# Attention with two fp16 parts per query and key, two heads on the two halves of the partitions, and the mask added within the maximum

**Trace summary.** One profiled execution on the slowest core, in us unless ns is written; L12 is line 12 of the kernel. 1 busy time (PEld: TensorE's weight loads), 2 busy tenths in 40 slices (PEclk: granted clock), 3 DMA queues, 4 the chain that ended last, 5 costly groups with the idle time before them and its releaser, 6 DMA issues.

```text
span 1452.4 us, 22245 instructions
## 1 busy us (share of the span) xinstructions
PE 1055.4 (73%) x6985; PEld 637.1 (44%) x6985; DVE 1017.7 (70%) x1986; ACT 863.0 (59%) x1340; POOL 505.0 (35%) x601
## 2 busy tenths in 40 slices
PE   4679888788989898566543766528786888871996
PEld 2334444454545454343112444314444665650664
DVE  0566565666575682469786899846988799985785
ACT  1116454444444456253574998816787899992797
POOL 7103231313231333488740000056641643204760
PEclk9759998989899999776665999869998999995999
DMA  4982646636372801663221455468551644314452
GB/s 65 171 106 62 85 80 82 114 57 106 70 115 47 125 11 47 178 158 113 99 86 44 132 195 193 138 220 271 177 162 40 186 148 147 102 60 148 139 170 73
DMA packets 144544, 171.42 MB, mean 118 GB/s; under 512 B 33928, under 2 KB 120355, under 8 KB 144302
## 3 DMA queue, kind: packets, MB, share of 16 engines
q1 hardware_dynamic: 127024, 116.33, 35.4%
q0 software_dynamic: 17408, 53.64, 12.2%
HBM read 100.25 MB, written 69.41 MB: 117 GB/s over the span
## 4 chain that ended last, share of the span: by engine, by line
DVE 20%; ACT 14%; PE 12%; issue 6%; POOL 3%; DMA 3%; SPq 1%; ACTq 0%; POOLq 0%; DVEq 0%
PE exp_ps L2137 3%; ACT ct L1536 2%; ACT ct L1547 2%; DVE state L1962 2%; DVE rb L1878 2%; DVE rb L1876 2%; ACT L1548 2%; ACT e_xT L1460 1%; PE exp_ps L2115 1%; DMA rs_dram<-rb 1%; DVE ct L1854 1%; POOL xg L1393 1%; ACT ct L1525 1%; DVE rb L1896 1%; POOL xg L1426 1%
## 5 line engine op out<-in xcount | busy, mean ns | idle before, releaser
L543 ACT ACTIVATE probs<-att_ps 128x512 f32<-128x512 f32 x320 | 175.8, 609 | 168.0 <-PE att_ps L783 167.1
L605 DVE TENSOR_REDUCE neg_max<-att_ps 128x1 f32<-128x512 f32 (+3 forms) x448 | 217.1, 532 | 70.7 <-PE att_ps L774 68.8
L773 PE MATMUL att_ps<-k_stack,q_stack 96*128 96x512 bf16 (+3 forms) x512 | 162.1, 358 | 67.6 <-DVE neg_max L605 33.4
L1393 POOL DMA_INDIRECT xg<-rs_dram,pos x64 | 75.1, 1174 | 237.5 <-DMA rs_dram<-rb 208.6
L2115 PE MATMUL exp_ps<-e_ident,state 128*128 128x128 f32 x400 | 63.3, 311 | 104.8 <-DVE state L1962 34.9
L2137 PE MATMUL exp_ps<-w_top,h_hl 128*128 (+2 forms) x280 | 83.9, 362 | 67.2 <-issue 32.1
L783 PE MATMUL att_ps<-q_stack,k_stack 98*128 98x512 bf16 (+3 forms) x512 | 126.2, 321 | 8.7 <-DMA q_stack<-max_parts 6.5
L774 PE MATMUL att_ps<-mask_q,identb 128*128 128x128 bf16 x512 | 125.8, 251 | 0.0
L2254 PE MATMUL exp_ps<-e_xT,w 128*128 128x128 f16 x432 | 102.5, 239 | 31.1 <-DVE e_xT L1669 28.4
L773 PEld LDWEIGHTS att_ps<-k_stack,q_stack 96*128 96x128 bf16 x512 | 54.5, 109 | 139.7 <-DVE neg_max L605 92.7
L450 POOL TENSOR_TENSOR wait_carrier<-wait_carrier 128x1 f32<-128x1 f32 x64 | 12.3, 193 | 291.8 <-ACT probs L543 291.8
(11 more groups left out here) (292 smaller groups left out, 2803.3 us busy)
## 6 DMA issues: line engine op xcount, KB each, us to landing
rs_dram<-rb SPq DMA_DIRECT2D x18, 1024.0 KB, 4.6
parts_dram<-parts SPq DMA_DIRECT2D x48, 256.0 KB, 2.6
q_stack<-parts_dram SPq DMA_DIRECT2D x96, 128.0 KB, 5.9
k_stack<-parts_dram SPq DMA_DIRECT2D x96, 128.0 KB, 8.8
xg<-xs_dram SPq DMA_DIRECT2D x72, 130.0 KB, 2.1
rs_dram<-rb SPq DMA_DIRECT2D x18, 512.0 KB, 2.9
xv_dram<-state SPq DMA_DIRECT2D x16, 512.0 KB, 4.3
x_in<-in_L_attn_encodings SPq DMA_DIRECT2D x8, 512.0 KB, 9.7
```

Source lines behind the costliest of these rows:

```text
L543: nc.scalar.activation(probs[:, pair % 4, u, :], src, ACT.Exp).then_inc(free, 1)
L605: return v.tensor_reduce(out, scores, AX.X, ALU.max, negate=True)
L773: t_.matmul(out, stationary, moving, start=True, stop=False)
```

**Starting point.**

| | before |
|---|---|
| median of 3 runs | 1452.84 us (1450.12 to 1456.79) |
| span of the profiled execution | 1452.4 us |
| PE busy in the span | 1055.4 us (73%) |
| DVE busy | 1017.7 us (70%) |
| ACT busy | 863.0 us (59%) |
| POOL busy | 505.0 us (35%) |
| mean granted TensorE clock | 0.859 of full speed |

**Computes.**

```python
def _L0_attn_ref(encodings, attn_W, attn_b, out_W, out_b):
    H = 16; HS = D // H                                   # D = 256, HS = 16
    qkv = encodings @ attn_W + attn_b
    qkv = qkv.reshape(b, n, H, 3 * HS).transpose(0, 2, 1, 3)
    q, k, v = jnp.split(qkv, 3, axis=-1)
    scores = jnp.einsum('bhki,bhqi->bhkq', k, q) / math.sqrt(HS)
    mask = jnp.arange(n)[:, None] <= jnp.arange(n)[None, :]
    scores = jnp.where(mask, scores, jnp.float32(NEG_INF))
    prob = jax.nn.softmax(scores, axis=2)
    combined = jnp.einsum('bhkq,bhkl->bhql', prob, v)
    out = combined.transpose(0, 2, 1, 3).reshape(b, n, d)
    return out @ out_W + out_b

x = _layernorm(x + _L0_attn_ref(x, ...))
x = _layernorm(x + _L0_ffn_ref(x, ...))                   # the experts: untouched
```

**Change tried.** Queries and keys are split into two fp16 parts, three products of parts are kept (48 rows), and even and odd heads stand at partitions 0 and 64 of the stacks, with the matmuls of two such heads issued one behind the other to two PSUM banks. The two rows of the maxima are held scaled by 1/64, against key rows of 64. By query, the mask is no longer added by a matmul: VectorE reads the scores and the mask in one instruction that adds and takes the maximum, one for each block, from three banks in turn. The exponentials are taken from units of two banks at once (20 instructions of 1024 columns a sequence in place of 40 of 512). ScalarE now copies both halves of the turned x and of the turned heads, and the values; the values' bias is folded into the output's bias once. VectorE no longer takes part in the split in the steady loop; GpSimd makes the low part. Weights come in with their columns as they lie in DRAM and are sorted by VectorE. All eight sequences are written out (no loop of the engines), and the order of the work is laid out in 20 waves a sequence, each with one key unit and one by-query wave four ahead.

```diff
-STACK = 6 * HS
+PAIRS = HEADS // 2
+HALF = P // 2
+STACK = 3 * HS
...
-Q_PARTS = (0, 0, 0, 1, 1, 2)
-K_PARTS = (0, 1, 2, 0, 1, 0)
+Q_PARTS = (0, 0, 1)
+K_PARTS = (0, 1, 0)
...
-        MAIN, MAXIMA, OUTPUTS, TURNED = 4, 4, 6, 7
+        MAIN, MAXIMA, MAX_BANKS, OUTPUTS = 2, 4, 3, 7
...
+        KEYS = QUADS_OF_HEADS * WAVES
+        LEAD = 4
+
+        AT_TURN2, AT_OUT3, AT_V, AT_TURN3, AT_X, AT_Q, AT_OUT0, AT_A = 1, 2, 3, 4, 5, 7, 8, 8
+        AT_K, AT_TURN0, AT_O, AT_OUT1, AT_TURN1, AT_MAX, AT_OUT2 = 10, 11, 11, 13, 15, 16, 18
...
+        def unit(i):
+            return ps[:, 2 * i:2 * i + 2, :]
...
             for c in range(KC):
-                for t in range(2):
-                    sp.dma_start(wqk[:, c, t, :].rearrange("p (h d) -> p h d", d=HS),
-                                 w_cols[t, c]).then_inc(weights_in, 16)
-                sp.dma_start(wv[:, c, :].rearrange("p (h d) -> p h d", d=HS), w_cols[2, c]).then_inc(weights_in, 16)
+                sp.dma_start(w_all[:, c, :], attn_W[c * P:(c + 1) * P, :]).then_inc(w_in, 16)
...
                     for j, part in enumerate(rows):
-                        sp.dma_start(stack[j * HS:(j + 1) * HS, heads, :],
-                                     parts_dram[s, half, part, m].rearrange("(h i) n -> i h n", i=HS)
-                                     ).then_inc(stack_full[p][m], 16)
+                        src = parts_dram[s, half, part, m].rearrange("(r a i) n -> a i r n", a=2, i=HS)
+                        for a in range(2):
+                            row = a * HALF + j * HS
+                            sp.dma_start(stack[row:row + HS, pairs, :], src[a]).then_inc(stack_full[p][m], 16)
...
-                g.tensor_tensor(parts[:, 2, s, :], qk32[:, s, :], parts[:, 1, s, :],
+                g.tensor_tensor(parts[:, 1, m, :], qk32[:, m, :], parts[:, 0, m, :],
                                 ALU.subtract).then_inc(parts_ready, 1)
...
-                    for u in range(BLOCKS):
-                        src, free = filled(st, f"e{pair}{u}")
-                        nc.scalar.activation(probs[:, pair % 4, u, :], src, ACT.Exp).then_inc(free, 1)
...
+            def exps(b, k):
+                src, free = filled(b, f"e{k}")
+                quad, wave = divmod(k, WAVES)
+                nc.scalar.activation(probs[:, quad % 2, 2 * wave:2 * wave + 2, :], src, ACT.Exp).then_inc(free, 1)
...
-            def row_max(out, scores):
-                return v.tensor_reduce(out, scores, AX.X, ALU.max, negate=True)
...
+            def block_max(s, a, pair, i, bank, cols):
+                n = (i + 1) * P
+                at = (a * PAIRS + pair) * NT + i
+                return v.tensor_tensor_reduce(masked[:, bank, cols], ps[:, MAXIMA + bank, cols], mask_q[:, TOK - n:], 1.0, LOWEST, ALU.add,
+                                              ALU.max, row_max[:, s % 2, at:at + 1])
...
-            def scores(out, stationary, moving, mask, at):
-
-                t_.matmul(out, stationary, moving, start=True, stop=False)
-                return t_.matmul(out[:, at:at + P], identb[:], mask, start=False, stop=True)
...
+            def by_query(s, a, pair, i, out):
+
+                return t_.matmul(out, stacked(q_stack, s, a, STACK, pair, slice(i * P, (i + 1) * P)),
+                                 stacked(k_stack, s, a, STACK, pair, slice(0, (i + 1) * P)), start=True, stop=True)
+
+            def by_key(s, a, pair, i, out):
+
+                return t_.matmul(out, stacked(k_stack, s, a, STACK + 2, pair, slice(i * P, (i + 1) * P)),
+                                 stacked(q_stack, s, a, STACK + 2, pair, slice(i * P, TOK)), start=True, stop=True)
...
+                for pr, i, cols in blocks:
+                    for a in range(2):
+                        last = by_key(b, a, pr, i, dst[:, a, cols])
+                last.then_inc(done, 1)
...
+            for wave in range(KEYS):
+                maxima(0, wave)
+            turn_maxima(0)
+            for wave in range(LEAD):
+                maxima(1, wave)
+            for b in range(SEQS):
+                for k in range(KEYS):
+                    keys(b, k)
+                    if b + 1 < SEQS and k == AT_MAX:
                         turn_maxima(b + 1)
...
+                    if max_wave(b, k):
+                        maxima(*max_wave(b, k))
...
```

More of the change, by code:

```diff
@@ L251, in attention @@
[L251 to L263, removed]
@@ new lines, in attention, with spot, max_spot, max_uses @@
+        ORDER += [(SEQS - 1, "a"), (SEQS - 1, "o")]
+        NTH = {key: n for n, key in enumerate(ORDER)}
+        def spot(s, name):
+            n = NTH[s, name]
+            return n % MAIN, n // MAIN
+        def max_spot(s, wave, a):
+            n = 2 * (KEYS * s + wave) + a
+            return n % MAX_BANKS, n // MAX_BANKS
+        def max_uses(s, bank):
+            n = 2 * KEYS * s
+            return n // MAX_BANKS + (n % MAX_BANKS > bank)
+        def max_wave(b, k):
+            s, wave = (b + 1, k + LEAD) if k + LEAD < KEYS else (b + 2, k + LEAD - KEYS)
+            return (s, wave) if s < SEQS else None
@@ L276, in attention @@
         normed_out = normed_dram.rearrange("s (t p) d -> s p t d", p=P)
[L278 to L290, removed]
@@ new lines, in _ @@
+            pool.wait_ge(bias_o_ok, 1)
+            residual(0)
+            residual(1)
+            for b in range(SEQS):
+                for quad in range(QUADS_OF_HEADS):
+                    mask_first(b, quad)
+                    if quad == 1 and b + 2 < SEQS:
+                        low_parts(b + 2, 0)
+                    if quad == 2 and b + 2 < SEQS:
+                        low_parts(b + 2, 1)
+                    mask_rest(b, quad)
+                    if quad == 2 and 1 <= b < SEQS - 1:
+                        residual(b + 1)
@@ L519, in maxima, with take_values @@
-            def maxima(s, p, nth):
-                pass
+                    nc.scalar.activation(qk32[:, m, :], src[:, c, :], ACT.Identity, bias=bias_qk[:, m:m + 1], scale=scale)
+                    last = nc.scalar.activation(parts[:, 0, m, :], src[:, c, :], ACT.Identity,
+                                                bias=bias_qk[:, m:m + 1], scale=scale)
+                last.then_inc(free, 1)
+            def take_values(s):
+                src, free = filled(s, "v")
+                if s < 2:
+                    act.wait_ge(values_set, 4)
+                nc.scalar.copy(values[s % 2][:, :, :, 0:HS].rearrange("p t h d -> p (t h) d"),
+                               src.rearrange("p a (x d) -> p (a x) d", d=HS)).then_inc(free, 1)
@@ L558, in _, with turn_attn @@
-            sequences(act, front, maxima, step, tail)
+            def turn_attn(s):
+                src, free = filled(s, "a")
+                nc.scalar.copy(attnT[:], src).then_inc(free, 1)
+            def exps(b, k):
+                src, free = filled(b, f"e{k}")
+                quad, wave = divmod(k, WAVES)
+                nc.scalar.activation(probs[:, quad % 2, 2 * wave:2 * wave + 2, :], src, ACT.Exp).then_inc(free, 1)
+            for s in range(2):
+                turn_x(s)
+                project(s, "q")
+                project(s, "k")
+                take_values(s)
@@ new lines, in _ @@
+            for b in range(SEQS):
+                for k in range(KEYS):
+                    exps(b, k)
+                    if b and k == AT_OUT3 + 1:
+                        heads(b - 1, 3)
+                    if 1 <= b < SEQS - 1 and k == AT_V:
+                        take_values(b + 1)
+                    if b + 2 < SEQS and k == AT_X:
+                        turn_x(b + 2)
+                    if b + 2 < SEQS and k == AT_Q:
+                        project(b + 2, "q")
+                    if b and k == AT_A:
+                        turn_attn(b - 1)
+                    if k == AT_OUT0 + 1:
+                        heads(b, 0)
+                    if b + 2 < SEQS and k == AT_K:
+                        project(b + 2, "k")
+                    if k == AT_OUT1 + 1:
+                        heads(b, 1)
+                    if b and k == AT_MAX:
+                        rsqrt_guess(act, nc, norm, norm_sems, b - 1)
+                    if k == AT_OUT2 + 1:
+                        heads(b, 2)
@@ L560, in _ @@
+            heads(SEQS - 1, 3)
+            turn_attn(SEQS - 1)
+            rsqrt_guess(act, nc, norm, norm_sems, SEQS - 1)
         @block.vector
@@ new lines, in _, with first_lows @@
+            for p in range(2):
+                dve.wait_ge(values_set, 2 + p)
+                v.memset(values[p][:, :, :, HS:HS + 1], 1.0).then_inc(values_set, 1)
+            dve.wait_ge(bias_ok, 1)
+            for c in range(KC):
+                last = v.tensor_copy(bias_v[:, c, :], ps[:, OUTPUTS, 4 + c:5 + c].to_broadcast([P, P]))
+            last.then_inc(bias_v_ok, 1)
+            def first_lows(s, half):
+                m = slice(2 * half, 2 * half + 2)
+                i, use = spot(s, ("q", "k")[half])
```

(128 more changed lines are left out.)

746 lines of the change are left out of this document (299 added, 447 removed).

**Effect.** Faster: a run takes 3.7% less time than it did.

The changed kernel takes 1398.98 us (median of 4 runs, 1396.11 to 1402.74) against 1451.48 us before on the same chips: a ratio of 0.9634, with a 95% interval of 0.9607 to 0.9662. It is 52 us faster; 120 us were forecast, and the time lies above the range of 1285 to 1385 us. The profiled execution spans 1394.3 us; the experts start at 542.5 us, 53.0 us earlier than the 595.5 us of before, so the gain lies in the attention. The experts, whose code is the same, took 851.8 us instead of 856.9 in these two executions, within the 7 us by which runs of one kernel differ.

A forecast was written before the change was run, and what follows sets the result against it. The prediction took TensorE and VectorE as nearly level, with waits between them, at 49 us a sequence. Savings of 91 us (steady sequences), 7 (first maxima), 12 (start) and 10 (last sequence and tail) summed to 120: 1333 us, between 1285 and 1385.

The forecast's parts named there:

- Two heads side by side: Score matmuls on different partition halves, if they overlap, save TensorE up to half their time, some 8 us a sequence.
- The engines' work: Steady sequence: TensorE 40 to 45 us, VectorE some 38, ScalarE near 32.
- VectorE's 38: VectorE a sequence: 1 to 2 us more for 64 instructions, about 6 back from splits, values and copies, leaving some 38.
- The strongest way to a slower kernel: Fused addition and maximum takes two passes, VectorE needs about 70 us a sequence, kernel about 1500 us; chance of slower 0.05.
- 49 us for a sequence: Steady attention sequence falls from 62 to 49 us, VectorE and TensorE nearly level with waits between; 91 us saved in seven.
- The tail: The end of the attention, counted with the last sequence: about 10 us saved.
- a lesser risk: TensorE, waiting more, is granted the half clock of the first maxima, leaving a gain of 50 us or so.
- The start: Start of the kernel without the weights' scattered loads and GpSimd's memsets: about 12 us saved.
- The first maxima: Maxima of the first sequence, 42 us, should take 35 with a third bank: 7 us saved.

The follow-up runs named there:

- The kernel without the steady DMA wait: The changed kernel with key projection and stack load moved earlier and VectorE's residual sum one wave earlier: 1377.6 us.

**Why the direction was right and the size wrong.**

The forecast was a faster kernel by 120 us; it became faster by 52 us. Nearly half of that is an earlier start, the rest mostly lighter work of TensorE and VectorE in the middle sequences; the missing part went into TensorE's waits, which grew while its work shrank.

**The main cause of the gain.** The attention ends 53 us earlier. 25 us of it are the start: the first by-query scores at 34.6 us instead of 59.5. Another 7 us are the maxima of the first sequence (35.6 us instead of 42.8), and 22.5 us are the by-key work of the eight sequences; what follows takes 1.6 us more. In a middle sequence TensorE's busy time fell from 57.0 to 46.0 us, because the score matmuls of two heads overlap and the mask matmuls are gone, and VectorE's from 42.8 to 35.4 us. That TensorE's work counts is shown by a run: with the 64 mask matmuls a sequence put back, the changed kernel took 1438.6 us instead of 1399.0, and a middle sequence 3.1 us longer for 8.3 us more of TensorE's busy time. Put back between matmuls on half of the partitions, each cost 0.13 us, where one had held TensorE for 0.06 us in the kernel before, so the 40 us aren't what their removal gave. That VectorE's work counts too is shown by the run with narrow maxima, below. How the 6.2 us by which a middle sequence became shorter divide between the two, no run shows.

**Two heads side by side: right.** The forecast left open whether matmuls on different partition halves overlap. The timelines show it (first the kernel before, then after):

```profile
266.20 0.38 PE L773 MATMUL att_ps<-k_stack,q_stack 96*128 96x512 bf16 x1
266.42 0.22 PE L774 MATMUL att_ps<-mask_q,identb 128*128 128x128 bf16 x1
```

```profile
293.16 0.38 PE L751 MATMUL att_ps<-k_stack,q_stack 48*128 48x512 f16 x2
293.38 0.38 PE L756 MATMUL att_ps<-q_stack,k_stack 50*128 50x512 f16 x2
```

One matmul of 512 columns held TensorE for 0.22 us before; two of them hold it for 0.22 us after. The forecast put up to 8 us a sequence on this and at least 3 on the mask matmuls; the busy time fell by 11.0 us. The Trainium skill, TensorE: Matmul & The Clock Gate, section "Part 3: Packing small matmuls — row/col tiling", says that matmuls on different row groups of the array run at once; this trace agrees, with twice the columns in the same 0.22 us.

**The engines' work: near.** Forecast were 40 to 45 us of TensorE a sequence, 38 of VectorE and 32 of ScalarE; measured were 46.0 (43.4 in sequences with a clock of 0.91), 35.4 and 29.5. VectorE's 38 doesn't follow from the forecast's own terms: 39 of 60 us, which is 40 in a sequence of 62, with 1 to 2 more and 6 less, make 35 to 36, and that came. ScalarE was said to stay near 32, but its row was 27 of 60 us. The strongest way to a slower kernel, a fused addition and maximum that passes its columns twice, didn't come: 688 ns for 512 columns, against 691 for a plain addition from PSUM.

**The step that failed: 49 us for a sequence.** It was put together as the busiest engine's work, 40 to 45 us, and a few microseconds of waits. The work came nearly so; the waits of TensorE didn't shrink with it but grew from 10.6 to 15.4 us in a middle sequence, and at a lower clock (0.875 instead of 0.905) the work that was left took longer. Such a sequence took 61.4 us instead of 67.6. Measured as the forecast did it, by-query work from the first by-key matmul on, it was (473.6 - 70.2) / 136 x 20 = 59.3 us for 20 waves, against 62.3 before: 21 us saved in seven sequences instead of 91. The tail, for which 10 us were forecast, gave nothing: from the last by-query maximum to the experts it is 68.9 us instead of 57.1, and four waves that are now done ahead, 11.9 us, account for the difference. In the last 130 us of by-key work TensorE's idle time rose from 14.8 to 34.1 us. The parts of this:

- *New waits from the two-bank units.* With two units of two banks, a projection or residual sum holds half of the ring until all of it is read. Before, a middle sequence waited on TensorE for score banks, the stacks and the normalised heads alone (5.4, 2.7 and 1.1 us in the one from 310.85 to 377.90 us); after, it waits 2.7 us for VectorE's residual sum and 3.4 us for ScalarE's evictions besides (264.12 to 323.86 us). That the larger units brought these waits is read from the timelines; no run went back to single banks.
- *The way of the parts through DRAM.* TensorE stood 3.3 to 5.3 us a middle sequence for the stacks; in the kernel before it was 2.7 and 3.3 us in the two from 310.85 to 443.88 us. With the key's projection and the load moved forward the kernel took 1382.3 us; with the residual sum one wave earlier as well, 1377.6 us; with the residual sum alone 1398.6 us, no gain. These waits together are 21 us of the 66 us by which the forecast was missed.
- *The clock.* TensorE works at either of two levels, 1.2 or 2.4 GHz, and after stretches with waits the traces show the lower one: the same 32 output matmuls take 4.49 us instead of 2.36. No output matmul was slow in the kernel before, where the low stretches fell on others (0.66 of full speed from 360 to 370 us). The longest took 617 ns before and 1062 ns after. Within the changed kernel, sequences with the same matmuls and a mean clock of 0.91 and 0.84 show TensorE busy for 43.4 and 48.7 us, and take 60.0 and 62.9 us, although the latter have the shorter waits (14.2 us instead of 16.6). When the wait for the stacks was taken away, the idle time fell by 3.5 us a sequence and the busy time rose by 2.3. The forecast named this as a lesser risk in one sentence, "a gain of 50 us or so", and left it out of the sum. That the gain is 52 us is no proof of that sentence: between the sequences at 0.91 and the mean of the four lie 2.6 us of busy time and 1.4 us of length, of the 12 us by which the sequence was missed. The Trainium skill, TensorE: Matmul & The Clock Gate, section "HAM oscillation — how this bites in real kernels", tells of matmuls that run slow after each wait for a DMA. This trace has that: 4.00 us for the outputs after a DMA wait of 4.46 us. The Trainium skill, TensorE: Matmul & The Clock Gate, section "A second HAM failure mode: psum-queue depth-cycling" tells of a second form, where TensorE goes idle for short times between groups of matmuls while it cycles through PSUM banks. The kernel without the steady DMA wait agrees: 4.49 us for the outputs, after waits of 0.5 to 1.35 us for VectorE.
- *VectorE half in series.* With three banks for waves that fill two, TensorE stops for VectorE in stretches of plain waves (waits of 0.46 to 1.14 us), and VectorE stops for TensorE's scores elsewhere. With VectorE's maxima cut to 128 columns a block in the kernel that had both moves, 11.9 us of its work less a sequence gave 6.2 us, and 53 us in all (1324.6 us instead of 1377.6), though VectorE had been busy for 61% of the time only. 3.6 of the 6.2 us were TensorE's own busy time for unchanged matmuls, at a clock of 0.93 instead of 0.863.

My own account of that series, that VectorE starves in the 3.7 us projections and should be fed in their middle, didn't hold: with a by-query wave put into each projection the kernel with both moves took 1392.7 us instead of 1377.6, its waits no shorter (11.3 us a sequence instead of 10.5) and its clock lower (0.845 instead of 0.863). What sets the clock from one order of the same matmuls to another stays open, and no run held the clock up by itself, so its share of the loss is known only from pairs of sequences. The start was underestimated: 12 us forecast, 25 measured; with the weights scattered by the DMA again the kernel took 1405.6 us, so that is 6.6 us of it, and the rest wasn't taken apart. The first maxima were forecast at 35 us and took 35.6, with four waves of the next sequence among them.

**What to carry to other kernels.**

When one engine runs its work in a fixed order and shares shallow PSUM rings with two others, a sequence costs that engine's work at the clock it is granted, and every wait in its order, not the busiest engine's time and a bit. So size a saving by listing, for the engine's order after the change, what each unit of the ring waits for; banks that are merged for cheaper instructions (1.03 us for two banks instead of 2 x 0.60 here) make the ring half as deep. And look at the outputs' duration in the timeline after each wait: if identical matmuls take 4.5 us there and 2.4 us elsewhere, part of what a shorter matmul stage saves goes back through the clock. Look at the last sequences by themselves too: here they gained nothing.

**What the runs showed of the hardware.**

- The fused addition and maximum shows as two records, one of 688 ns for 512 columns and a reading of the accumulator of 83 ns. The reading starts together with the next instruction: two of 512 columns start at 302.95 and 303.57 us, 0.62 us apart.
- Work taken from VectorE made TensorE's unchanged matmuls cheaper: 43.5 us busy a sequence instead of 47.1, with a clock of 0.93 instead of 0.86.
- Order alone did the opposite: the same matmuls with by-query waves moved into the projections kept TensorE busy for 49.6 us instead of 47.1, and cost 15 us.
- Mask matmuls on all 128 partitions, put between score matmuls on half of them, added 0.13 us of TensorE's busy time each; behind score matmuls of 96 rows, in the kernel before, one held TensorE for 0.06 us.
